# Backward row sums moved to TensorE, a plain distance table, and the rounding constant made by bit operations on ScalarE's scaled copy

### What does this kernel compute?

```python
# per batch entry: align ctx (512 x 512) to layernorm(x) by dynamic time warping
D = sqrt(max(|a|^2 + |b|^2 - 2 a b^T, 0))          # 512 x 512
R[i, j] = D[i, j] + min(R[i-1, j], R[i, j-1], R[i-1, j-1])
path = backtrack(R)                                # from the last cell to the first
x = x + (for each column j: sum of ctx[i] over the path's cells (i, j))
# feed forward, both operands of each product quantised to FP4 in blocks of 16
def fp4(v):                                        # along the last dimension
    scale = max(max(|block|) / 6, 1e-12)
    return nearest_of(0, .5, 1, 1.5, 2, 3, 4, 6)(|v| / scale) * sign(v) * scale
z = layernorm(x)
h = silu(fp4(z) @ fp4(w_gate).T) * (fp4(z) @ fp4(w_up).T)    # 512 -> 1408
x = x + fp4(h) @ fp4(w_down).T
```

### Which lines change?

Three things are changed. The row sums of the backward stage, one VectorE reduction per chunk, become 17 matmuls with the identity, spread over four pairs of slots, and a copy by ScalarE (the last chunk keeps the reduction). The table holds plain rows of 512 distances, so the partitions are ordered by entry and then by block, reversed, and the constants follow that order; each load of a chunk becomes two transfers. In the weights, ScalarE makes a copy scaled by 2^22 of the quotients, VectorE cuts it to its exponent with two bit operations in one instruction, and the lower bound moves into the addition and subtraction. 22 units instead of 18 are cut finely in their first half.

```diff
-        sp.dma_start(self.Dr[:, j * CH:(j + 1) * CH, 1:1 + CW],
-                     table[:, k * BODY + j * CH:k * BODY + (j + 1) * CH, :]).then_inc(self.loaded[j], 16)
+        for b in range(B):
+            first = (b * (TOP + SLOTS) + k * BODY + j * CH) * D + (CB - 1) * CW
+            rows = bass.AP(table.tensor, first, [[LAG * D - CW, CB], [D, CH], [1, CW]])
+            sp.dma_start(self.Dr[b * CB:(b + 1) * CB, j * CH:(j + 1) * CH, 1:1 + CW],
+                         rows).then_inc(self.loaded[j], 16)
...
-                    sp.dma_start(store_view[:, b * SLOTS + t * P:b * SLOTS + t * P + P, :].rearrange("c p j -> p c j"),
-                                 s0[:, q, :].rearrange("p (c j) -> p c j", j=CW)
-                                 ).then_inc(first_stored if t == 0 else stored, 16)
+                    sp.dma_start(table[b, TOP + t * P:TOP + (t + 1) * P, :],
+                                 s0[:, q, :]).then_inc(first_stored if t == 0 else stored, 16)
...
-            if step == 0:
-                nc.vector.scalar_tensor_tensor(X[:, 0:rows, :], N[:, lo:lo + rows, 0:1 + 2 * CW:2], 0.0,
-                                               gr[:, slot:slot + rows, :], ALU.is_gt, ALU.mult).then_inc(x_done, 1)
-            else:
...
-                    nc.vector.tensor_reduce(red[:, slot:slot + rows], X[:, 0:rows, :], AX.X,
-                                            ALU.add).then_inc(sum_done, 1)
+            if chunk > 1:
+                dve.wait_ge(summed, chunk - 1)
+            nc.vector.scalar_tensor_tensor(X[:, chunk % 2, 0:rows, :], N[:, lo:lo + rows, 0:1 + 2 * CW:2], 0.0,
+                                           gr[:, slot:slot + rows, :], ALU.is_gt, ALU.mult).then_inc(x_done, 1)
...
+        def add_columns(chunk, part):
+            rows = CH if chunk else CH - skipped
+            if part == 0:
+                pe.wait_ge(x_done, chunk + 1)
+                if chunk > 1:
+                    pe.wait_ge(sum_done, chunk - 1)
+            for k in range(part * 5, min(part * 5 + 5, 1 + CW)):
+                last = nc.tensor.matmul(sums[:, chunk % 2, 0:rows], c["ident"][0:PD, 0:PD],
+                                        X[:, chunk % 2, 0:rows, k], start=(k == 0), stop=(k == CW))
+            if part == 3:
+                last.then_inc(summed, 1)
...
+                before = chunk - 1 - (pair == 0)
+                if before >= 0:
+                    add_columns(before, (pair - 1) % 4)
...
+        def keep_sums(chunk):
+            rows, slot = CH if chunk else CH - skipped, SLOTS - CH * (chunk + 1)
+            act.wait_ge(summed, chunk + 1)
+            nc.scalar.activation(red[:, slot:slot + rows], sums[:, chunk % 2, 0:rows], ACT.Copy).then_inc(sum_done, 1)
...
-COUNT_ROWS = (1, 3)
+COUNT_ROWS = (1,)
...
-FINE = 18
+FINE = 22
...
+    def mask(self, dve, w, first, last):
+        nc, (n, g, _, k) = self.nc, self.of(w)
+        if first == 0:
+            dve.wait_ge(self.lifted[n], g * 2 + 2)
+        if first < k:
+            p = self.q[n]["p"][:, first * P:min(last, k) * P].bitcast(U32)
+            nc.vector.tensor_scalar(p, p, 0x7F800000, 0x00400000, ALU.bitwise_and, ALU.bitwise_or)
...
-        if step == 0:
-            if i == 0 and w < FINE:
-                dve.wait_ge(self.raised[n], g * 4 + 4)
-            nc.vector.tensor_tensor(q["a"][:, at], q["a"][:, at], q["p"][:, at], ALU.add)
-        elif step == 1:
-            nc.vector.tensor_tensor(q["a"][:, at], q["a"][:, at], q["p"][:, at], ALU.subtract)
+        if step < 2:
+            nc.vector.scalar_tensor_tensor(q["a"][:, at], q["p"][:, at], MAGIC, q["a"][:, at], ALU.max,
+                                           ALU.subtract if step else ALU.add)
...
-                if step < 2:
-                    act.wait_ge(self.masked[n], before + k)
-                    nc.scalar.activation(p, p, ACT.Relu, bias=self.c["minus_magic"][:, 0:1],
-                                         scale=MAGIC).then_inc(self.raised[n], 1)
-                else:
-                    act.wait_ge(self.raised[n], g * 4 + step - 1)
-                    nc.scalar.activation(p, p, ACT.Identity, bias=self.c["magic"][:, 0:1]).then_inc(self.raised[n], 1)
+                nc.scalar.activation(self.q[n]["p"][:, at], self.q[n]["a"][:, at], ACT.Copy,
+                                     scale=2.0 ** 22).then_inc(self.lifted[n], 1)
```

More of the change, by code:

```diff
@@ L43 @@
 CHUNKS_ = ITER * NCH
+TOP = LAG * (CB - 1)
 BIG = 1e30
@@ L77, in after @@
         pool.wait_ge(constants_ready, n[0])
-    for name, v in (("ident32", 0.0), ("tiny", 1e-30), ("ones", 1.0), ("ident", 0.0), ("shift_right", 0.0),
-                    ("shift_left", 0.0), ("big_edge", BIG), ("last_edge", 0.0), ("zero_edge", BIG),
+    for name, v in (("ident32", 0.0), ("tiny", 1e-30), ("ones", 1.0), ("ident", 0.0), ("shift_back", 0.0),
+                    ("shift_on", 0.0), ("big_edge", 0.0), ("last_edge", 1.0), ("zero_edge", BIG),
                     ("minus_magic", -MAGIC), ("magic", MAGIC), ("minus_ident", 0.0), ("code_plus", 0.0),
@@ L86, in make_constants @@
     pool.wait_ge(constants_ready, n[0])
-    for name, base in (("ident32", 0), ("ident", 0), ("shift_right", B), ("shift_left", -B)):
+    for name in ("ident32", "ident"):
         t = c[name]
         after(pool.affine_select(out=t[:, :], in_=t[:, :], compare_op=ALU.not_equal, fill=1.0,
-                                 base=base, pattern=[[-1, P]], channel_multiplier=1))
-    after(pool.affine_select(out=c["select"][:, :, :], in_=c["select"][:, :, :],
[L93 to L101, removed]
+                                 base=0, pattern=[[-1, P]], channel_multiplier=1))
+    for name, base, left in (("shift_back", -1, 0), ("shift_on", 0, 1)):
+        t = c[name][:, :].rearrange("p (b n) -> p b n", n=CB)[:, :, left:left + CB - 1]
+        after(pool.affine_select(out=t, in_=t, compare_op=ALU.not_equal, fill=1.0,
+                                 base=base, pattern=[[-CB, B], [-1, CB - 1]], channel_multiplier=1))
+    after(pool.affine_select(out=c["select"][:, :, :], in_=c["select"][:, :, :],
+                             compare_op=ALU.not_equal, fill=1.0, base=-(CB - 1),
+                             pattern=[[1, CB], [-CB, B]], channel_multiplier=1))
+    for b in range(B):
+        for name, partition, value in (("big_edge", CB - 1, BIG), ("zero_edge", CB - 1, 0.0), ("last_edge", 0, 0.0)):
+            t = c[name]
+            after(pool.affine_select(out=t[:, :], in_=t[:, :], compare_op=ALU.not_equal, fill=value,
+                                     base=-(b * CB + partition), pattern=[[0, 1]], channel_multiplier=1))
     for name, value in (("minus_ident", -1.0), ("code_plus", KCODE), ("code_minus", -KCODE)):
@@ L108, in make_constants, with distances @@
     return n[0]
-def distances(nc, x, ctx_in, store_view, table, head, tail, rings, late, c, constants_ready, fill, stored):
+def distances(nc, x, ctx_in, table, rings, late, c, constants_ready, fill, stored):
     with ExitStack() as es:
@@ L180, in _ @@
                 sp.wait_ge(fill_ready, 1)
[L181 to L183 removed]
+                for b in range(B):
+                    for rows_ in (table[b, 0:TOP, :], table[b, TOP + S:, :]):
+                        n = rows_.shape[0] * D // big.shape[1]
+                        sp.dma_start(rows_.rearrange("(p r) j -> p (r j)", p=n), big[0:n, :]).then_inc(filled, 16)
+                sp.wait_ge(filled, 32 * B)
                 for q, (b, t) in enumerate(TILES):
                     sp.wait_ge(dist_ready, q + 1)
[L186 to L188 removed]
+                    sp.dma_start(table[b, TOP + t * P:TOP + (t + 1) * P, :],
+                                 s0[:, q, :]).then_inc(first_stored if t == 0 else stored, 16)
                     if q == FIRST:
@@ L367, in _, with step @@
                 rings.fill(pool, c)
[L369 to L373, removed]
+                n += 1
+                def step(ins):
+                    nonlocal n
+                    ins.then_inc(constants_ready, 1)
+                    n += 1
+                    pool.wait_ge(constants_ready, n)
+                for name, inner, outer in (("keep", 1.0, 0.0), ("up", 0.0, BLOCKED)):
+                    t = late[name]
+                    step(nc.gpsimd.memset(t[:, :], outer))
+                    step(nc.gpsimd.affine_select(out=t[:, :], in_=t[:, :], compare_op=ALU.is_ge, fill=inner,
+                                                 base=-(2 * CB - 1), pattern=[[1, CB]], channel_multiplier=1))
+                    step(nc.gpsimd.affine_select(out=t[0:CB, :], in_=t[0:CB, :], compare_op=ALU.is_ge, fill=outer,
+                                                 base=CB - 2, pattern=[[-1, CB]], channel_multiplier=-1))
                 for q in range(T - 1):
@@ L507, in late_groups, with recurrence @@
     return [g for g in range(CB - 1) if (S + LAG * g + LAG - 1) // CH == chunk]
-def recurrence(nc, es, block, table, rings, codes, gr, late, codes_ready, path_room, c, fill, stored):
```

(61 more changed lines are left out.)

46 lines of the change are left out of this document (19 added, 27 removed).

### Where does the old version spend its time?

The page is one execution under the profiler, slowest core; times in us unless marked ns, Lnnn a source line. Parts: engine busy times, 40 slices in busy tenths (PEclk is TensorE's granted clock), DMA queues, the critical chain, the costliest instruction groups (busy, mean ns, idle before and its releaser), DMA issues. The chain is left out here.

```text
span 808.4 us, 12500 instructions; the slowest of 8 cores (804.0 to 808.4 us)
## 1 busy us (share of the span) xinstructions
PE 539.2 (67%) x2890; PEld 299.8 (37%) x2890; DVE 722.8 (89%) x4082; ACT 354.2 (44%) x1102; POOL 93.2 (12%) x107
## 2 busy tenths in 40 slices
PE   3963566666666666645555455453679799999996
PEld 2422343443343444322222222222435354445453
DVE  5787999999999999989999999998489978977893
ACT  3562455555555466654444444455023132232331
POOL 2330000000000000000000000000324532322211
PEclk9885555555555555555555555555589899999998
DMA  8265111111111111130000000000100000000000
GB/s 252 37 71 52 27 25 25 34 24 24 35 24 24 36 24 22 22 104 28 23 14 24 27 11 25 11 0 1 66 14 13 14 27 14 14 14 14 14 13 27
DMA packets 85799, 25.69 MB, mean 32 GB/s; under 512 B 76128, under 2 KB 76640, under 8 KB 85664
## 3 DMA queue, kind: packets, MB, share of 16 engines
q1 hardware_dynamic: 85728, 24.90, 14.3%
HBM read 19.66 MB, written 5.23 MB: 31 GB/s over the span
## 5 line engine op out<-in xcount | busy, mean ns | idle before, releaser
L618 PE MATMUL f_edge<-f_R,shift_right 64*64 64x2 f32 x636 | 117.7, 253 | 117.5 <-DVE f_R L578 112.9
L618 PEld LDWEIGHTS f_edge<-f_R,shift_right 64*64 64x64 f32 x636 | 90.3, 201 | 177.6 <-DVE f_R L578 177.6
L650 ACT ACTIVATE f_u<-f_edge,big_edge 64x2 f32<-64x2 f32 x318 | 82.1, 258 | 138.0 <-PE f_edge L618 137.2
L779 DVE TENSOR_TENSOR_SCAN b_N<-codes,b_N 64x33 f16<-64x33 f16 x636 | 135.6, 213 | 6.3
L810 PE MATMUL b_edge<-b_N,shift_left 64*64 64x2 f16 x318 | 66.8, 210 | 109.9 <-DVE b_N L779 103.8
L828 ACT ACTIVATE codes<-b_edge,last_edge 64x2 f16<-64x2 f32 x318 | 83.8, 264 | 110.1 <-PE b_edge L810 106.4
L1606 PE MATMUL m_gu<-wgu,m_xT 128*128 128x512 f16 (+1 forms) x576 | 122.1, 370 | 0.7 <-ACT m_xT L1354 0.7
L578 DVE TENSOR_TENSOR_SCAN f_R<-f_u,f_Dr 64x17 f32<-64x17 f32 x636 | 111.3, 175 | 1.2
L572 DVE TENSOR_TENSOR f_u<-f_R 64x16 f32<-64x16 f32 x636 | 101.4, 159 | 4.7 <-PEq L161 3.9
L810 PEld LDWEIGHTS b_edge<-b_N,shift_left 64*64 64x64 f16 x318 | 39.6, 124 | 157.3 <-DVE b_N L779 156.6
L1606 PEld LDWEIGHTS m_gu<-wgu,m_xT 128*128 128x128 f16 x576 | 56.7, 100 | 59.3 <-issue 5.8
(11 more groups left out here) (180 smaller groups left out, 972.8 us busy)
## 6 DMA issues: line engine op xcount, KB each, us to landing
p_raw<-in_L_ffn_w_gate_dram SPq DMA_DIRECT2D x11, 256.0 KB, 2.9
p_raw<-in_L_ffn_w_up_dram SPq DMA_DIRECT2D x11, 256.0 KB, 2.9
f_Dr<-table SPq DMA_DIRECT2D x80, 32.0 KB, 2.3
d_xin<-in_x_dram SPq DMA_DIRECT2D x4, 512.0 KB, 7.1
table<-d_s SPq DMA_DIRECT2D x8, 256.0 KB, 4.7
m_craw<-in_ctx_dram SPq DMA_DIRECT2D x2, 1024.0 KB, 5.9
m_xin<-in_x_dram SPq DMA_DIRECT2D x8, 256.0 KB, 2.6
p_raw<-in_L_ffn_w_down_dram SPq DMA_DIRECT2D x8, 256.0 KB, 2.5
```

The costliest lines, as they stand in the source:

```text
L618: nc.tensor.matmul(edge[:, (s // 2) % 2, 0:2], c["shift_right"][0:PD, 0:PD], R[:, r - 1:r + 1, CW], start=True, stop=True).then_inc(shifte ...
L650: nc.scalar.activation(u[:, at:at + 2, 0], edge[:, (s // 2) % 2, 0:2], ACT.Identity, bias=c["big_edge"][0:PD, 0:1]).then_inc(placed, 1)
L779: nc.vector.tensor_tensor_scan(N[:, rho, 0:1 + 2 * CW], codes.halves(SLOTS - 1 - done), N[:, (rho + 1) % BODY, 0:1 + 2 * CW], 1.0, ALU.is_ ...
```

### How long did it take before?

| | us |
|---|---|
| median of 3 runs | 810.55 (809.77 to 830.37) |
| the profiled execution: its time | 810.37 |
| its span (slowest core) | 808.4 |
| VectorE busy | 722.8 (89%) |
| TensorE busy, matmuls | 539.2 (67%) |
| ScalarE busy | 354.2 (44%) |
| GpSimd busy | 93.2 (12%) |
| VectorE busy, 100 to 300 us (forward) | 199.99 of 200 |
| VectorE busy, 430 to 520 us (backward) | 87.77 of 90 |
| TensorE busy, matmuls, 430 to 520 us | 44.12 of 90 |
| granted TensorE clock, 60 to 520 us | 0.50 of full speed |

### What was predicted before the run?

VectorE was taken to set the pace in both recurrence stages. Savings of 8.6 and 3.4 us made 12, less 2 for late edge values, plus 2 from the table: 810.5 - 10 - 2 = 798 us, range 788 to 808.

### Faster or slower?

The kernel now needs 2.1% more time.

The changed kernel took 827.27 us (median of 5 runs, 826.75 to 828.55); the ratio to the kernel before is 1.0212, with a 95% interval of 1.0185 to 1.0239. That ratio sets the two shortest runs of the kernel before (809.77 and 810.55 us; in the profiled one, 810.37 us, every core had the full TensorE clock in the feed-forward part) against runs of the changed kernel in which at least two cores ran it at 0.81, so it is not the effect of the change. The kernel before has run five times in all, and the other three runs took 830.07, 830.37 and 831.82 us, longer than any run of the changed kernel.

What follows compares the result with a forecast made beforehand.

Steps and rivals of the forecast that it cites:

- The forward pace holds: Forward recurrence: two 64-column fills per row and the 128-column mask stay, so its pace was expected not to change.
- Wide fills cost 0.055 us and narrow ones nothing: Backward stage: narrow fills hide behind the scan, wide ones cost about 0.055 us each; 156 fewer wide operations save 8.6 us.
- the two scans without a fill, 0.54 us together: Backward stage: a trace reading taken as 0.27 us a row without a fill, the base for pricing fills.
- The 0.17 us taken for an operation on a whole unit: Backward stage: price of each whole-unit operation; 20 of 32 go, saving 3.4 us.
- Two microseconds off for edge values that arrive late: Backward stage: 2 us taken off the 12 us gain because edge values arrive too late more often.
- The matmuls cost nothing, at 0.029 us each: Row sums on TensorE: five matmuls per pair of rows take 0.14 us and fit its gap, at no cost.
- The gap of half a microsecond: Backward stage: the TensorE gap per pair of rows, half a microsecond, into which five row-sum matmuls were to fit.
- The plain table gives back 2 us: Ahead of the first recurrence row: whole-row stores return about 2 us of VectorE's 3.9 us wait.
- The strongest way to the other side: Backward stage: matmuls and sum copy delay each of 318 pairs 0.1 us, giving 830 us; slower by over 2%: chance 0.04.

### Why was the prediction wrong?

**The main cause of the measured 827.27 us** is the clock of the feed-forward part, and the prediction had no term for it: it took 810.5 us as its base, although one of the three runs at hand had taken 830.37 us. This is the first step that failed. With the granted clock at 0.81 in place of 1.00, that part took 263.7 us in the profiled execution after, against 241.3 us before: 22.4 us. It is not the change's doing: in 26 more runs of the kernel before, 108 of 208 cores had the low clock, and with each row-sum matmul issued twice only 16 of 96. One core at 0.81 is enough to set the time of all eight, and each of the five runs after had at least two. In one execution of the changed kernel with 16 of the 17 matmuls of each row sum left out, the cores at full clock ended at 794.6 to 797.8 us and those with the low clock at 813.9 to 816.7 us. At full clock the change is worth -3.3 us per core (medians, 806.5 to 803.2 us), where 12 were forecast. What decides whether a core gets the low clock stays open.

**The forward pace holds:** right. Two fills of 64 columns per row stayed, and 285.7 us became 284.6. The three-operand addition costs 204 ns against 203.

**Wide fills cost 0.055 us and narrow ones nothing:** right in kind, priced a little low. The median row takes 0.255 us with a 64-column fill and about 0.325 us with one of 128, a step of 0.07. Without waits the backward rows fell from 200.5 to 185.5 us, 15.0 where 12 were forecast. Part of the reading behind it was wrong, and that it came so near is luck: the two scans without a fill, 0.54 us together, start 0.314 us apart, as 0.54 runs to the end of the second, and so are not 0.27 us a row. That second row is an even one, with two waits ahead of its scan; in the kernel before, rows without a fill took 0.317 us in even rows and 0.250 us in odd ones. The 0.17 us taken for an operation on a whole unit was read from no row: the two scans around one are 0.46 us apart, and against a narrow row of 0.252 us the trace gives 0.20.

**Two microseconds off for edge values that arrive late:** this is the second step that failed, and with it went the gain of the stage. Waiting in the backward rows grew by 15.3 us, from 13.3 to 28.6. The step took VectorE to set the pace because it was busy without a gap. But the loop scan, shift on TensorE, placing on ScalarE, fill, scan had hardly any slack behind it: already in the kernel before, VectorE goes on within 0.06 us of the end of the placing in 58% of the even rows, and in the changed kernel in 72%. A row that was shortened ran into it. The runs split the loss in two. With 16 of the 17 matmuls of each row sum left out, and TensorE's waits for them moved next to the one that stayed, the backward scans took 207.0 us against 214.1 in the changed kernel: the matmuls cost 7.1 us. The other 8 us of waiting are there with hardly a shift late (21.2 us against 13.3 before), most likely because the rows had become shorter than the loop. That the fill need not stand between the placing and the scan was shown by moving VectorE's wait for the placed value from ahead of the fill to behind it, with all matmuls kept: 206.6 us. The moved wait and the fewer matmuls were not run together, so that these 8 us can be had back is not shown.

**The matmuls cost nothing, at 0.029 us each:** wrong in size and in kind. The 0.029 us were read from other matmuls, of 64x2 against weights of 64x128, 81 in 2.31 us. The row sums load 64x64 weights for each 64x8 matmul, and five loads took 0.36 us, one every 0.053. The gap of half a microsecond was read too large as well: with the weight matmuls counted, TensorE was free for 45.9 of 90 us over 133 pairs, 0.34 us a pair. Five of these matmuls in a stream, 0.26 us, would still fit into that. The kind matters more: the free time does not lie at the moment when the shift is due. The prediction compared the work with the mean gap, not with the order of the queue, where a row sum and a weight matmul of 0.39 us can come to stand ahead of the next shift. Put into the kernel before alone, the move of the row sums lengthened its backward scans from 213.8 to 217.4 us.

**The plain table gives back 2 us:** right in mechanism, a little small. A store lands after 2.1 us in place of 4.7, and the wait ahead of the first row fell from 3.1 to 4.5 us on the eight cores to 0.8 or 0.9 us, by the medians 2.7 us. The first row came 3.0 us earlier by the medians; the 4.7 us between the two slowest cores hold a difference of the cores as well, as they end their distances at different times. The table was not tried alone.

**The strongest way to the other side** named the right mechanism, small matmuls that delay each pair's edge values by 0.1 us. It cost 7.1 us of the stage, not 318 x 0.1 = 32 us, and the 830 us it named were nearly met for another reason, the clock: that is luck.

### What carries over to other kernels?

An engine that is busy without a gap is not yet the limit: when a loop over several engines runs beside it with little slack, shorter work only turns into waiting, so the loop's own round trip is to be added up first, with everything that stands behind its waits. Work given to an engine with free time has a price when that engine is on such a loop, set by what stands ahead of the loop's instruction in its queue and not by the mean gap. A wait belongs right ahead of the instruction that reads the value: moving one behind an independent fill gave 7.5 us of the 214.1 here, although two waits then stood in a row ahead of the scan, which has a price of its own. And before two medians are compared, the granted clock of every core is to be read.

### What did the runs show of the hardware that was not expected?

- The low clock fell on pairs of neighbouring cores (0 and 1, 2 and 3, 4 and 5, 6 and 7): in the runs of the kernel before, of the changed one and of the experiments no pair was seen with one core low and the other not.
- The low clock came in a stretch of one length. 26 cores had it in the eight profiled executions; on each it began 3.5 to 5.6 us after the clock had risen to 1.00 in the feed-forward part, lasted 159.9 to 162.6 us, and gave way to 1.00 (two cores began a second one 4 us before their end; on one core TensorE was then still busy for 48.6 of the next 51 us). In the changed kernel's profile the rise came behind a gap of TensorE's work: 1.29 of 6 us busy from 628 us on, a clock of 0.73 there, 0.70 and 0.86 in the next stretches, then 0.81 up to 803 us. In the kernel before the same gap (2.13 of 6 us from 634 us on, clock 0.71) was followed by 0.72 and then 1.00. On other cores the low clock came already at an earlier rise, near 582 us. What decides between the two was not found.
- At a granted clock of 0.50, a stream of matmuls that each load 64x64 weights starts one every 0.053 us, while those with 64x128 weights and 64x2 columns started one every 0.027 us (81 in 2.31 us, the last one's own 0.16 us taken off). The Trainium skill, page "TensorE: Matmul & The Clock Gate", section "LDWEIGHTS (loading the stationary operand)", puts a load, in ns, at its columns divided by 1.2, by which an estimate for 64 columns is 53 ns. The first stream agrees with that.
- Waits that stand in a row have a price though the values are there. Four of them ahead of one matmul on TensorE delayed it by 0.17 us more than the usual (0.222 against 0.054 us after the scan, medians). On VectorE a scan with two waits straight ahead of it started 0.103 us after the end of the scan before it, one with a single wait 0.034 us (medians of rows without a fill, kernel before).
